# The floor of the attention penalty moves from VectorE, behind its turning, to GpSimd, ahead of it

## The chip, the cores and the metric

The kernel runs on one core of a Trainium2 chip. The time is the device time of one execution in microseconds (us): three runs of the kernel before gave 1181.47, 1183.14 and 1183.23, a median of 1183.14. One more execution was profiled; it took 1179.21 us, of which the profile's span covers 1177.5. The engines are PE (TensorE), DVE (VectorE), ACT (ScalarE), POOL (GpSimd) and SP (SyncE, which issues transfers). Each runs its own instructions in their written order and waits at semaphores for the others.

## The reference

A layer norm, then an attention and a mixture of experts beside it, all added to the stream; then a second layer norm, a second attention and a second mixture of experts. The change lies in the second attention (8 sequences of 512 tokens, 16 heads of 8). Its scores carry the logarithm of a penalty, one 512x512 plane a sequence:

```python
g = sigmoid(hidden @ Wg + bg)
res = (1 - Z_I) * max(1 - Z_I - Z_J, 0) + Z_I * min(1 - Z_I + Z_J, 1)
scope = clip((s - 2) ** (1 - g) + 2 - abs(i - j), 1e-32, 1)
log_pen = log(max(res * scope, 1e-32))
scores = q @ k.T / sqrt(HEAD_DIM) + log_pen
probs = softmax(scores)
```

## The kernel before, in words

The second attention works in 32 groups (8 sequences by 4 groups of 4 heads), each of 8 steps p = 0 to 7. A step scores two heads twice: PE writes one 128x1024 block of raw scores from which VectorE takes a row maximum (L1526, then L1167, for the group two ahead), and one block to which PE adds the folded logs and from which ScalarE takes the exponential (L1562 and L1574, then L898). Both kinds share three pairs of PSUM banks in turn (the ring), so that a scoring matmul waits for the maximum or exponential that last read its pair. On even steps PE also weighs the values (L1608).

Beside the ring there is one bank for everything else, the misc bank. Each user of it on PE first waits until the last one's content has been read (`take_misc`). In step 0 or 1 it holds turned maxima, in step 3 the context, in step 5 a turned block of penalties, in step 7 a projection or the gates' row.

A block of penalties is 128 query rows of one sequence; there are 32 blocks, numbered n. Its way through the engines before the change:

- ScalarE writes three parts u, t, s (`penalty_part`, L778, L781, L785) into the tile `pw`;
- VectorE joins them (`penalty_rows`, L1132 and L1136) into `pw[:, 3]`;
- PE turns the block by four transposes into the misc bank (`turn_penalty`, L1453);
- VectorE reads the bank, puts the floor of 1e-32 on it and writes it to SBUF (`penalty_out`, L1144), which frees the bank;
- ScalarE takes the log (`penalty_log`, L793) and its rounded high half (`penalty_log_hi`, L800);
- GpSimd takes the low half (`penalty_log_lo`, L643), and SP folds both halves into `lp` by transfers.

Blocks 0 to 3 go through before the first group, in the lead-in (the loop's iteration G = -2), one turning in each of the odd steps; there PE also turns the tiles of the normed stream (L1406) and forms gate logits (L1413), and ScalarE copies the turned tiles (L722, L723). Block 4 is turned in step 6 of iteration G = -1. Blocks 5 to 31 go one a group, in the steady part: `penalty_rows` in step 2, the turning in step 5, `penalty_out` in step 6, the log in step 7, the high half in step 0 of the next group. The last four groups have no penalties.

GpSimd's other work in the steady part: it adds the context to the stream (L609, behind `norm_ok`), scales and copies rows for the experts (L568, L545, L551, L557) and sends them by indirect transfers (L589).

The functions that the change touches, and what calls them:

Of the kernel before, what the change touches and what calls it, by code (L numbers as in the profile page):

```python
# [7 lines left out]
ALU = mybir.AluOpType  # L8
ACT = mybir.ActivationFunctionType
# [5 lines left out]
P = 128  # L15
# [37 lines left out]
NORM = (3, 4)  # L53
AV_OUT = (1, 2)
WEIGH_AT = (1, 0)
ROWS_AT, ROWS_OUT = 2, 6


def generic(l, b, g, which):
# [89 lines left out]
def program(nc, io, out):  # L149
    ctx = ExitStack()  # L150
    with ctx:
# [12 lines left out]
        w_blocks = wx[:, :].bitcast(F16).rearrange("p (n s f) -> p n s f", s=2, f=P)  # L164
        big = sb("big", [P, 16 * S])
        context = big[:, 0:NT * D].rearrange("p (t d) -> p t d", t=NT)
        penalty = big[:, 0:KB * S].rearrange("p (k q) -> p k q", k=KB)
        lnf = big[:, KB * S:2 * KB * S].rearrange("p (k q) -> p k q", k=KB)
        qst = sb("qst", [P, 2 * NG, S], F16)
        kst = sb("kst", [P, 2 * NG, S], F16)  # L170
# [319 lines left out]
        def _(pool):  # L490
# [133 lines left out]
            def choose(c):  # L624
# [10 lines left out]
                link(gp.tensor_copy(sidx[:, c, :], picked(slot)))  # L635
                link(gp.tensor_scalar(gate[:, c, :], picked(prob), 1.0 / (W_SCALE * H_SCALE), None, ALU.mult))

            def penalty_log_lo(n):
                at = slice(n % KB * P, (n % KB + 1) * P)
                pool.wait_ge(a["lphi_ok"], n + 1)  # L640
                if n >= KB:
                    pool.wait_ge(a["folded"], 64 * (n // KB))
                gp.tensor_tensor(lp_lo[:, :, at], lnf[:, :, at], lp_hi[:, :, at], ALU.subtract).then_inc(a["lplo_ok"], 1)  # L643

            for n in range(KB):
                penalty_log_lo(n)
            pool.wait_ge(xn_ok[1], B)
            next_stream(0)
# [2 lines left out]
            link(gp.memset(earlier, 1.0))  # L651
            gp.affine_select(out=earlier, in_=earlier, compare_op=ALU.is_gt, fill=0.0,
                             base=0, pattern=[[1, P]], channel_multiplier=-1).then_inc(krow_ok, 1)
            for G in range(GT):
                b, g = divmod(G, NG)
                if b + 1 < B:
                    penalty_log_lo(KB * (b + 1) + g)
                if G > 0:
                    add_context(G - 1)
                if g == 1:  # L660
                    rows_lo(b)
                if b + 1 < B and g == NG - 1:
                    next_stream(b + 1)
                if G == 2:
                    scan()
                elif G == 4:
                    choose(0)
                    choose(1)
                if scatter_at(G) is not None:
                    send_rows(*scatter_at(G))  # L670
# [13 lines left out]
        def _(act):  # L684
# [40 lines left out]
            def attention_scalar(l):  # L725
# [61 lines left out]

                def penalty_log(n):
                    at = slice(n % KB * P, (n % KB + 1) * P)
                    act.wait_ge(a["pen_ok"], n + 1)  # L790
                    if n >= KB:
                        act.wait_ge(a["lplo_ok"], n - KB + 1)
                    nc.scalar.activation(lnf[:, :, at], penalty[:, :, at], ACT.Ln, scale=2.0 ** LN_OFFSET).then_inc(a["ln_ok"], 1)  # L793

                def penalty_log_hi(n):
                    at = slice(n % KB * P, (n % KB + 1) * P)
# [56 lines left out]
                def after_exp(b, g, p):  # L853
                    G = NG * b + g
                    if l == 0 and (G, p) == (8, 0):
                        act.wait_ge(cleared, 5)
                        with nc.allow_non_contiguous_dma(reason="one index per slot"):
                            act.dma_start(rows.ap().rearrange("(k p) w -> p k w", p=P)[:, :, ROW - 1:ROW].bitcast(I32),
                                          spare.unsqueeze(2)).then_inc(d_blank, 16)
                    if p == MAXIMA[l] and G + 1 < GT:  # L860
                        maxima_out(G + 1)
                    if p == AV_OUT[l] and G > 0:
                        averages_out(G - 1)
                    if p in GENERIC[l]:
                        what = generic(l, b, g, GENERIC[l][p])
                        if what is None:
                            pass
                        elif what[0] in ("q", "k"):
                            part_hi(what[1], "qk".index(what[0]), m0[:, :])
                        elif what[0] == "v":  # L870
                            values_out(what[1])
                        elif what[0] == "zrow":
                            gates_row(what[1])
                        elif what[0].startswith("weights"):
                            expert_weights(int(what[0][-1]))
                    if l == 1 and p >= 5:
                        n = KB * (b + 1) + g + 2
                        if n < NT:
                            penalty_part("uts"[p - 5], *divmod(n, KB))
                    if l == 1 and p == NI[1] - 1 and KB * (b + 1) + g + 1 < NT:  # L880
                        penalty_log(KB * (b + 1) + g + 1)
                    if l == 1 and p == 0 and KB * (b + 1) + g < NT:
                        penalty_log_hi(KB * (b + 1) + g)
                    if l == 1 and (b, g, p) == (0, 0, 3):
                        act.wait_ge(g_sub, 1)
                        nc.scalar.activation(gt[:, 1, :, :], gt[:, 1, :, :], ACT.Exp).then_inc(g_exp, 1)
# [89 lines left out]
        def _(dve):  # L976
# [133 lines left out]
            def attention_vector(l):  # L1110
# [25 lines left out]
                    vec.scalar_tensor_tensor(pw[:, 3, :], pw[:, 2, :], 1.0, pw[:, 0, :], ALU.min, ALU.mult  # L1136
                                             ).then_inc(a["penq_ok"], 1)

                def penalty_out(n):
                    b, i = divmod(n, KB)  # L1140
                    dve.wait_ge(a["pent_ps"], n + 1)
                    if b > 0:
                        dve.wait_ge(a["ln_ok"], n - KB + 1)
                    vec.tensor_scalar(penalty[:, :, i * P:(i + 1) * P], m0[:, :].rearrange("p (k q) -> p k q", k=KB),  # L1144
                                      1e-32, None, ALU.max).then_inc(a["pen_ok"], 1)

                def maxima(n):
                    G, p = divmod(n, NI[l])
                    pair, hp = pair_of("M", l, n), p % 2
# [65 lines left out]
                def after_maxima(b, g, p):  # L1215
# [3 lines left out]
                    n = KB * (b + 1) + g + 1  # L1219
                    if l == 1 and p == ROWS_AT and n < NT:  # L1220
                        penalty_rows(n)
                    if l == 1 and p == ROWS_OUT and n < NT:
                        penalty_out(n)
                    at = divmod(NI[l] * G + p - 1, NI[l])
                    if G > 0 and p == 0 or p - 1 in GENERIC[l]:
                        what = generic(l, *divmod(at[0], NG), GENERIC[l].get(at[1], ""))
# [15 lines left out]
                for G in range(-2, GT):  # L1242
                    for p in range(NI[l]):
                        if l == 1 and G == -2:
                            if p + 4 < B:
                                tiles_in(l, p + 4)
                            if p % 2 == 0:
                                penalty_rows(p // 2)
                            else:
                                penalty_out(p // 2)  # L1250
                        if G + 2 < GT:
                            maxima(NI[l] * (G + 2) + p)
                        if G >= 0:
# [1 line left out]
                        elif l == 1 and G == -1:  # L1255
                            if p == 5:
                                penalty_rows(KB)
                            elif p == 7:
                                penalty_out(KB)
                    if G == -2:  # L1260
                        if l == 1:
                            dve.wait_ge(ze_ok, 2)
# [132 lines left out]
        def _(pe):  # L1395
# [20 lines left out]
            def attention_tensor(l):  # L1416
# [31 lines left out]
                def turn_penalty(b, i):  # L1448
                    n = KB * b + i
                    take_misc()  # L1450
                    pe.wait_ge(a["penq_ok"], n + 1)
                    for kb in range(KB):
                        last = transpose(m0[:, kb * P:(kb + 1) * P], pw[:, 3, kb * P:(kb + 1) * P], ident[:, :])  # L1453
                    last.then_inc(a["pent_ps"], 1)
                    taken[0] = (a["pen_ok"], n + 1)

                def turn_maxima(G):
                    take_misc()
# [388 lines left out]
```

## Time and profile before

| what | value |
|---|---|
| three runs | 1181.47, 1183.14, 1183.23 us |
| profiled execution, its span | 1179.21 us, 1177.5 us |
| PE busy | 1028.0 us (87%) |
| DVE busy | 870.9 us (74%) |
| ACT busy | 768.2 us (65%) |
| POOL busy | 449.9 us (38%) |
| PE's part of the chain that ended last | 65% |
| DVE's part of that chain | 22%, of which 13% are maxima (L1167) |

The page gives shares of the whole span, over stages with different limits. The lead-in of the second attention lies at about 470 to 520 us, its groups at 520 to 962 us. A group of the steady part takes 14.7 us. In a row of the timeline the bracket at its end is how long the engine sat idle before the row, and what ended that.

### The profile page before, as it was taken

How to read it: one execution, taken by the hardware profiler on the slowest of the kernel's cores; microseconds unless marked ns; L12 is line 12 of the kernel's file. 1: busy time of each engine (PE TensorE's matmuls, PEld its weight loads, DVE VectorE, ACT ScalarE, POOL GpSimd, SP SyncE). 2: the span in 40 equal slices, each digit the busy share in tenths (PEclk: the TensorE clock that was granted, in tenths of full speed). 3: DMA queues.
4: the chain of work that ended last, by engine and by line, in shares of the span. 5: the costliest groups of instructions: out<-in, count | busy, mean ns of one | idle time of the engine just before them, and what ended most of it. 6: DMA issues, size and time to landing. Idle time of an engine off the chain costs nothing.

```text
span 1177.5 us, 22781 instructions
## 1 busy us (share of the span) xinstructions
PE 1028.0 (87%) x8468; PEld 453.9 (39%) x8468; DVE 870.9 (74%) x1311; ACT 768.2 (65%) x1076; POOL 449.9 (38%) x673
## 2 busy tenths in 40 slices
PE   3788878888877995768989999999999999899996
PEld 2523333333323453622222222222222222698865
DVE  3667767766675597797878888888888761588877
ACT  1146656656556213646768888888888767798885
POOL 2023334433333870130434644242424232177750
PEclk9569999989898897558999999999999999999999
DMA  6302172202200441210110303030303112333335
GB/s 162 124 2 67 35 77 84 85 22 84 84 22 26 131 138 38 88 36 2 36 64 26 111 27 102 19 100 19 100 20 99 26 31 82 111 89 96 90 103 156
DMA packets 98362, 82.85 MB, mean 70 GB/s; under 512 B 22384, under 2 KB 90736, under 8 KB 98256
## 3 DMA queue, kind: packets, MB, share of 16 engines
q1 hardware_dynamic: 78288, 70.92, 20.5%
q0 software_dynamic: 4544, 9.38, 2.4%
q10 hardware_dynamic: 15424, 1.11, 1.5%
q8 instruction: 70, 1.15, 0.4%
q14 instruction: 36, 0.29, 0.1%
HBM read 38.24 MB, written 34.49 MB: 62 GB/s over the span
## 4 chain that ended last, share of the span: by engine, by line
PE 65%; DVE 22%; issue 4%; ACT 3%; POOL 2%; DMA 2%; ACTq 1%; SPq 1%; DVEq 0%
PE av L1608 15%; DVE mx L1167 13%; PE ring L1574 9%; PE ring L1526 7%; PE ring L1562 5%; PE misc L1470 3%; PE ring L1716 3%; PE ring L1774 3%; PE misc L1427 2%; PE ring L1789 2%; POOL routed_y L676 2%; DVE parts L1117 2%; PE misc L1453 2%; PE ring L1750 1%; PE misc L1433 1%
## 5 line engine op out<-in xcount | busy, mean ns | idle before, releaser
L1167 DVE TENSOR_REDUCE mx<-ring 128x2 f32<-128x1024 f32 (+2 forms) x448 | 504.6, 1146 | 141.6 <-PE ring L1526 139.8
L898 ACT ACTIVATE probs<-ring 128x1024 f32<-128x1024 f32 (+1 forms) x448 | 427.1, 963 | 212.0 <-PE ring L1562 110.6
L1608 PE MATMUL av<-probs,wx 128*32 128x512 f32 (+3 forms) x2048 | 237.1, 548 | 2.6 <-ACT av_s L755 1.8
L1562 PE MATMUL ring<-qst,kst 32*128 32x512 f16 (+3 forms) x1024 | 171.1, 353 | 54.9 <-DVE mx L1167 50.8
L530 POOL TENSOR_SCALAR_AFFINE_SELECT probs<-probs 128x256 f32<-128x256 f32 x256 | 101.4, 408 | 262.6 <-ACT probs L898 261.4
L1526 PE MATMUL ring<-kst,qst 32*128 32x128 f16 (+3 forms) x1408 | 172.5, 311 | 6.7 <-DVE mx L1167 6.5
L1574 PE MATMUL ring<-lp,fold 128*64 128x512 f16 x1024 | 163.4, 400 | 0.0
L1526 PEld LDWEIGHTS ring<-kst,qst 32*128 32x128 f16 x1408 | 52.7, 95 | 207.2 <-issue 166.8
L643 POOL TENSOR_TENSOR big<-big,lp_hi 128x512 f16<-128x512 f32 x32 | 37.8, 1181 | 183.0 <-ACT lp_hi L800 182.0
L676 POOL DMA_INDIRECT routed_y<-pw,probs x78 | 87.6, 1123 | 47.5 <-DVE pw L1356 24.7
L1562 PEld LDWEIGHTS ring<-qst,kst 32*128 32x128 f16 x1024 | 43.4, 92 | 110.8 <-DVE mx L1167 96.5
L1608 PEld LDWEIGHTS av<-probs,wx 128*32 128x32 f32 x2048 | 44.8, 111 | 91.7 <-issue 69.0
L609 POOL TENSOR_TENSOR x<-x,big 128x128 f32<-128x128 f32 x32 | 14.5, 452 | 171.1 <-DVE big L1188 171.1
L1179 DVE RECIPROCAL rec<-misc 128x16 f32<-128x16 f32 x64 | 16.2, 253 | 77.5 <-PE misc L1470 77.5
L589 POOL DMA_INDIRECT slot_rows<-w_rows,stats x64 | 63.2, 988 | 19.1 <-issue 14.6
L1789 PE MATMUL ring<-wx,big 128*128 x312 | 57.9, 273 | 2.5 <-DVE big L1341 1.8
L1574 PEld LDWEIGHTS ring<-lp,fold 128*64 128x64 f16 x1024 | 36.4, 109 | 60.4 <-issue 60.4
L1774 PE MATMUL ring<-pw,wx 128*128 128x256 f16 x468 | 57.5, 273 | 0.6 <-issue 0.6
L1303 DVE SCALAR_TENSOR_TENSOR lp<-ring,nb,lp 128x512 f32<-128x512 f32 x64 | 48.0, 750 | 9.5 <-PE ring L1716 6.2
L1341 DVE SCALAR_TENSOR_TENSOR big<-lp,big 128x1024 f16<-128x1024 f32 x39 | 47.4, 1216 | 1.0 <-ACT big L951 1.0
L1774 PEld LDWEIGHTS ring<-pw,wx 128*128 x468 | 45.5, 98 | 6.0 <-issue 1.0
L1470 PEld LDWEIGHTS misc<-ident,av_s 128*128 128x128 f32 x256 | 28.6, 148 | 47.8 <-issue 47.8
(215 smaller groups left out, 1495.9 us busy)
## 6 DMA issues: line engine op xcount, KB each, us to landing
qk_parts<-parts SPq DMA_DIRECT2D x48, 256.0 KB, 2.8
qst<-qk_parts SPq DMA_DIRECT2D x64, 128.0 KB, 2.5
kst<-qk_parts SPq DMA_DIRECT2D x64, 128.0 KB, 2.6
probs<-slot_rows SPq DMA_DIRECT2D x39, 130.0 KB, 2.2
slot_rows<-w_rows SPq DMA_DIRECT2D x26, 193.5 KB, 2.8
weight_halves<-lp SPq DMA_DIRECT2D x8, 512.0 KB, 3.0
lp<-lp_hi SPq DMA_DIRECT2D x16, 256.0 KB, 3.8
lp<-big SPq DMA_DIRECT2D x16, 256.0 KB, 4.4
```

Source lines behind the costliest of these rows:

```text
L530: last = gp.affine_select(out=t, in_=t, compare_op=ALU.is_ge, fill=0.0, base=0, pattern=[[0, 2], [1, P]], channel_multiplier=-1)
L589: gp.indirect_dma_start(rows.ap(), bass.IndirectOffsetOnAxis(ap=sidx[:, c, n:n + 1], axis=0), stage[:, b % 2, t, :], None).then_inc(d_scat ...
L676: gp.indirect_dma_start(routed_y.ap(), bass.IndirectOffsetOnAxis(ap=slot_x[:, 2 * (k % SLOT_PAIRS) + t, D + 1:D + 2].bitcast(I32), axis=0) ...
L898: nc.scalar.activation(dst, src, ACT.Exp, scale=1.0 / (QK_SCALE * QK_SCALE)).then_inc(a["exp_ok"], 1)
L1167: vec.tensor_reduce(dst, src, AX.X, ALU.max).then_inc(a["m_ok"], 1)
L1470: last = transpose(m0[:, qb * P:(qb + 1) * P], av_s[:, qb * P:(qb + 1) * P], ident[:, :])
L1526: return mm(pair[:, h, to], qst[rows[h], i, q], kst[rows[h], i, k], **flags)
L1562: return mm(pair[:, h, to], kst[rows[h], i, k], qst[rows[h], i, q], **flags)
L1574: mm(pair[64 * half:64 * half + 64, h, :], fold[:, :], lp[:, b % 2, half, kb, :], start=False, stop=True).then_inc(a["s_ps"], 1)
L1608: mm(av[32 * j:32 * j + 32, q:q + width], vexp[:, b % 2, kb, HG * g + j, :], t[:, h, at:at + width], start=quad == 0, stop=quad == NI[l] / ...
L1774: last = mm(to, w_blocks[:, bass.ds(first_of[k] + c, 1), hw, :], slot_xT[:, k % 4, hx, :], start=(i == 0), stop=(i == 2))
L1789: last = mm(to, tile_split[:, k % 3, 0, rows_c], both, start=(c == 0), stop=(c == FC - 1))
```

## The change

GpSimd puts the floor on `pw[:, 3]`, in place, before PE turns it (`penalty_floor`, one TENSOR_SCALAR of 128x512 in fp32). PE's turning waits for that (`pen_ok`) where it waited for VectorE's product (`penq_ok`). VectorE's `penalty_out` is gone; ScalarE takes the log straight from the misc bank and thereby frees it (`ln_ok`). In the steady part the log moves from step 7 to step 5, ahead of the part u.

```diff
-ROWS_AT, ROWS_OUT = 2, 6
+ROWS_AT, LOG_AT = 2, 5
...
+            def penalty_floor(n):
+                pool.wait_ge(a["penq_ok"], n + 1)
+                gp.tensor_scalar(pw[:, 3, :], pw[:, 3, :], 1e-32, None, ALU.max).then_inc(a["pen_ok"], 1)
...
+            penalty_floor(0)
             for n in range(KB):
+                if n + 1 < KB:
+                    penalty_floor(n + 1)
                 penalty_log_lo(n)
...
+            penalty_floor(KB)
             for G in range(GT):
                 b, g = divmod(G, NG)
                 if b + 1 < B:
                     penalty_log_lo(KB * (b + 1) + g)
+                    if KB * (b + 1) + g + 1 < NT:
+                        penalty_floor(KB * (b + 1) + g + 1)
...
                 def penalty_log(n):
-                    act.wait_ge(a["pen_ok"], n + 1)
+                    act.wait_ge(a["pent_ps"], n + 1)
...
-                    nc.scalar.activation(lnf[:, :, at], penalty[:, :, at], ACT.Ln, scale=2.0 ** LN_OFFSET).then_inc(a["ln_ok"], 1)
+                    nc.scalar.activation(lnf[:, :, at], m0[:, :].rearrange("p (k q) -> p k q", k=KB), ACT.Ln,
+                                         scale=2.0 ** LN_OFFSET).then_inc(a["ln_ok"], 1)
...
+                    if l == 1 and p == LOG_AT and KB * (b + 1) + g + 1 < NT:
+                        penalty_log(KB * (b + 1) + g + 1)
                     if l == 1 and p >= 5:
...
-                    if l == 1 and p == NI[1] - 1 and KB * (b + 1) + g + 1 < NT:
-                        penalty_log(KB * (b + 1) + g + 1)
...
-                def penalty_out(n):
-                    b, i = divmod(n, KB)
-                    dve.wait_ge(a["pent_ps"], n + 1)
-                    if b > 0:
-                        dve.wait_ge(a["ln_ok"], n - KB + 1)
-                    vec.tensor_scalar(penalty[:, :, i * P:(i + 1) * P], m0[:, :].rearrange("p (k q) -> p k q", k=KB),
-                                      1e-32, None, ALU.max).then_inc(a["pen_ok"], 1)
...
                 def turn_penalty(b, i):
                     n = KB * b + i
                     take_misc()
-                    pe.wait_ge(a["penq_ok"], n + 1)
+                    pe.wait_ge(a["pen_ok"], n + 1)
...
-                    taken[0] = (a["pen_ok"], n + 1)
+                    taken[0] = (a["ln_ok"], n + 1)
```

On GpSimd, in the lead-in between the splitting of the experts' weights (L600, after it L599) and the rows for the experts (L568, after it L567), the low halves (L643, after it L646) stood in a row before:

```order
L600 TENSOR_TENSOR lp<-big,lp 128x8x128 [waits split_ok]
L643 TENSOR_TENSOR big<-big,lp_hi 128x4x128 [waits lphi_ok_1] x4
L568 TENSOR_SCALAR w_rows<-x,lnw 128x128 [waits d_blank,xn_ok1]
L568 TENSOR_SCALAR w_rows<-x,lnw 128x128 x3
L545 TENSOR_SCALAR x<-x,lnw 128x128 [waits chain_gpsimd]
```

The floors (L639) now stand between them; the second floor is ahead of the first low half:

```order
L599 TENSOR_TENSOR lp<-big,lp 128x8x128 [waits split_ok]
L639 TENSOR_SCALAR pw<-pw 128x512 [waits penq_ok_1] x2
L646 TENSOR_TENSOR big<-big,lp_hi 128x4x128 [waits lphi_ok_1]
L639 TENSOR_SCALAR pw<-pw 128x512 [waits penq_ok_1]
L646 TENSOR_TENSOR big<-big,lp_hi 128x4x128 [waits lphi_ok_1]
L639 TENSOR_SCALAR pw<-pw 128x512 [waits penq_ok_1]
L646 TENSOR_TENSOR big<-big,lp_hi 128x4x128 [waits lphi_ok_1] x2
```

Each floor waits for VectorE's product (`penq_ok`); GpSimd gets no other new work there.

On ScalarE, in steps 5 to 0 of a steady group, before, the log (L793, after it L802) stood behind the part s (L785):

```order
L898 ACTIVATE probs<-ring 128x1024 [waits av_ps_1,s_ps_1] x3
L778 ACTIVATE pw<-big 128x512 [waits penq_ok_1,zr_ok_1]
L898 ACTIVATE probs<-ring 128x1024 [waits av_ps_1,s_ps_1]
L781 ACTIVATE pw<-big 128x512
L898 ACTIVATE probs<-ring 128x1024 [waits av_ps_1,s_ps_1]
L732 ACTIVATE parts<-misc,bqk 128x512 [waits spilled_1,qk_ps_1]
L785 ACTIVATE pw<-dist,big 128x512
L793 ACTIVATE big<-big 128x4x128 [waits lplo_ok_1,pen_ok_1]
L898 ACTIVATE probs<-ring 128x1024 [waits av_ps_1,s_ps_1]
```

Now it stands ahead of the part u (L778, after it L787) and waits for PE's transposes:

```order
L908 ACTIVATE probs<-ring 128x1024 [waits av_ps_1,s_ps_1] x3
L802 ACTIVATE big<-misc 128x4x128 [waits lplo_ok_1,pent_ps_1]
L787 ACTIVATE pw<-big 128x512 [waits penq_ok_1,zr_ok_1]
L908 ACTIVATE probs<-ring 128x1024 [waits av_ps_1,s_ps_1]
L790 ACTIVATE pw<-big 128x512
L908 ACTIVATE probs<-ring 128x1024 [waits av_ps_1,s_ps_1]
L741 ACTIVATE parts<-misc,bqk 128x512 [waits spilled_1,qk_ps_1]
L794 ACTIVATE pw<-dist,big 128x512
L908 ACTIVATE probs<-ring 128x1024 [waits av_ps_1,s_ps_1]
```

The exponential of step 6 (L898, after it L908) has one more instruction ahead of it, that of the next group's step 0 one fewer.

## Rows read from the trace of the kernel before

**Rows 1.** Windows: stretch, length, busy PE, PEld, DVE, ACT, POOL; PEclk, DMA share, GB/s
```profile
470.00:520.00 50.00, 33.50 (x149) 24.41 (x149) 39.32 (x73) 27.23 (x47) 12.92 (x17) 0.50 0.27 77
600.00:915.00 315.00, 308.65 (x2345) 93.68 (x2341) 262.90 (x292) 262.10 (x338) 133.48 (x192) 0.99 0.21 61
```

**Rows 2.** Waits, 470 to 560 us, then 560 to 930 us: total us, times, longest
```profile
PE misc L1453 <- DVE pw L1136: 8.3, 4, 3.1
...
PEld ring L1562 <- DVE mx L1167: 27.2, 78, 2.5
```

**Rows 3.** Timeline, first round: start us, us, engine, line, what; idle before <-releaser
```profile
478.80 0.69 DVE L1136 SCALAR_TENSOR_TENSOR pw<-pw 128x512 f32<-128x512 f32 x1
...
479.64 1.09 PE L1453 MATMUL misc<-ident,pw 128*128 128x128 f32 x4 [3.12 <-DVE pw L1136]
...
483.70 1.23 DVE L1167 TENSOR_REDUCE mx<-ring 128x2 f32<-128x1024 f32 x1 [1.45 <-PE ring L1526]
```

**Rows 4.** Timeline, second round, with GpSimd beside VectorE
```profile
485.97 1.65 POOL L643 TENSOR_TENSOR big<-big,lp_hi 128x512 f16<-128x512 f32 x1 [50.81 <-ACT lp_hi L800]
...
486.64 1.52 DVE L1136 SCALAR_TENSOR_TENSOR pw<-pw 128x512 f32<-128x512 f32 x1
...
488.31 1.09 PE L1453 MATMUL misc<-ident,pw 128*128 128x128 f32 x4 [1.59 <-DVE pw L1136]
```

**Rows 5.** Timeline, third and fourth round
```profile
494.28 0.69 DVE L1136 SCALAR_TENSOR_TENSOR pw<-pw 128x512 f32<-128x512 f32 x1
...
495.32 1.12 PE L1453 MATMUL misc<-ident,pw 128*128 128x128 f32 x4
...
502.16 1.09 PE L1453 MATMUL misc<-ident,pw 128*128 128x128 f32 x4 [0.48 <-DVE pw L1136]
```

**Rows 6.** Timeline, between the fourth and the fifth turning
```profile
505.50 0.42 DVE L1046 COPY gt<-av 128x256 f32<-128x256 f32 x1 [0.39 <-ACT big L813]
...
517.13 1.09 PE L1453 MATMUL misc<-ident,pw 128*128 128x128 f32 x4 [3.13 <-DVE pw L1136]
```

**Rows 7.** Groups by form: busy us, mean ns, idle before; GpSimd's, then ScalarE's log
```profile
L597 POOL TENSOR_SCALAR big<-big 128x1024 f32<-128x1024 f32 x4 | 11.1, 2772 | 0.0
L545 POOL TENSOR_SCALAR x<-x,lnw 128x128 f32<-128x128 f32 x32 | 13.9, 445 | 0.8
L538 POOL CAST xsplit<-wx 128x512 f16<-128x512 f32 x8 | 4.9, 610 | 0.0
...
L793 ACT ACTIVATE big<-big 128x512 f32<-128x512 f32 x32 | 19.8, 619 | 3.9 <-DVE big L1144 3.9
```

**Rows 8.** Timeline, the hand-over from VectorE to GpSimd
```profile
708.17 0.29 DVE L1188 TENSOR_TENSOR big<-misc,rec 128x128 f32<-128x128 f32 x1
...
708.54 0.45 POOL L609 TENSOR_TENSOR x<-x,big 128x128 f32<-128x128 f32 x1 [4.66 <-DVE big L1188]
```

**Rows 9.** Timeline, one group of the steady part
```profile
704.67 0.69 DVE L1136 SCALAR_TENSOR_TENSOR pw<-pw 128x512 f32<-128x512 f32 x1
...
709.30 0.66 PE L1453 MATMUL misc<-ident,pw 128*128 128x128 f32 x4
...
709.44 1.02 ACT L898 ACTIVATE probs<-ring 128x1024 f32<-128x1024 f32 x1 [0.85 <-PE ring L1574]
...
711.49 0.68 DVE L1144 TENSOR_SCALAR big<-misc 128x512 f32<-128x512 f32 x1
...
712.49 1.23 DVE L1167 TENSOR_REDUCE mx<-ring 128x2 f32<-128x1024 f32 x1 [0.32 <-PE ring L1526]
...
712.91 1.13 PE L1427 MATMUL misc<-wx,wproj 128*128 128x512 f32 x2
...
713.05 1.02 ACT L898 ACTIVATE probs<-ring 128x1024 f32<-128x1024 f32 x1 [0.15 <-PE ring L1574]
```

**Rows 10.** Timeline, GpSimd's latest subtraction and the turning behind it
```profile
662.12 1.16 POOL L643 TENSOR_TENSOR big<-big,lp_hi 128x512 f16<-128x512 f32 x1
...
665.20 0.66 PE L1453 MATMUL misc<-ident,pw 128*128 128x128 f32 x4
```

More of the change, by code:

```diff
@@ L166, in program @@
         context = big[:, 0:NT * D].rearrange("p (t d) -> p t d", t=NT)
-        penalty = big[:, 0:KB * S].rearrange("p (k q) -> p k q", k=KB)
         lnf = big[:, KB * S:2 * KB * S].rearrange("p (k q) -> p k q", k=KB)
@@ L1221, in after_maxima @@
                         penalty_rows(n)
-                    if l == 1 and p == ROWS_OUT and n < NT:
-                        penalty_out(n)
                     at = divmod(NI[l] * G + p - 1, NI[l])
@@ L1248, in attention_vector @@
                                 penalty_rows(p // 2)
-                            else:
-                                penalty_out(p // 2)
                         if G + 2 < GT:
@@ L1257, in attention_vector @@
                                 penalty_rows(KB)
-                            elif p == 7:
-                                penalty_out(KB)
                     if G == -2:
```

## The prediction

> **What bounds the kernel now.** I read the windows first. In the steady part of the second attention PE is busy 308.65 of 315 us and VectorE 262.90 [rows 1]: PE is the bound, and 0.68 us less on VectorE in each group pays only where PE waits for VectorE at that place. In the lead-in no engine is full: PE 33.5 of 50 us, VectorE 39.3, ScalarE 27.2, at a granted clock of 0.50, that is the 1.2 GHz level [rows 1]. There a chain through all engines sets the time. Then the waits: in the lead-in PE's turning waits for VectorE's product four times, 8.3 us in all [rows 2]. In the steady part PE's load for the exponential's block waits for a maximum, 27.2 us over 25 groups [rows 2]. The timeline shows where: which turning has nothing else ahead of it [rows 3 to 6], and what surrounds VectorE's read-out in a steady group [rows 9].
>
> **The steady part: nothing.** VectorE's read-out starts at 711.49 and takes 0.68; the next maximum starts at 712.49 after 0.32 us idle, waiting for PE [rows 9]. Without the read-out VectorE idles 1.0 instead, and PE is served no earlier. The waits for maxima [rows 2] belong to other steps. The bank: its next user starts at 712.91, and the log that now frees it follows the exponential of 709.44 to 710.46, so it ends near 711.1, earlier than the read-out did (712.17) [rows 9]. The log waits for a turning that runs 709.30 to 709.96 [rows 9], over before the exponential is.
>
> ScalarE: the log's 0.62 us [rows 7] now stand ahead of step 6's exponential, which ends about 0.5 later, near 712.7; what needs it is PE's scoring in the next group's step 0, which comes after the 1.13 us that start at 712.91 [rows 9], so over a microsecond later. By step 0 ScalarE has caught up, because the same work is only in another order and it idled 0.15 before step 7 [rows 9]. The trace has no log that reads PSUM. The exponential reads twice as much of it in 1.02 us [rows 9], so the log lies between half of that, 0.51, and 1.02; I take 0.62, the log's own row at this size. At 1.02 step 6's exponential would end near 713.1, still in time.
>
> GpSimd: the product is ready at 705.36, the floor would end near 706.9, the turning starts at 709.30 [rows 9], so 2.4 us are free. GpSimd has nothing in that place, since it waits for the context until 708.54, idle 4.66 us [rows 8]. The tightest group is the one in which its subtraction runs late, 662.12 to 663.28; a floor behind it ends near 664.8 and the turning is at 665.20 [rows 10]. It holds by 0.4. If this cover went (a floor of 2 us), it would cost 0.1 to 0.2 in one group.
>
> **The floor's own price.** No row shows this form at 512 columns. One-input operations of GpSimd: 445 ns for 128 columns and 2772 for 1024 [rows 7], a slope of 2.60 ns a column; at 512 that gives 445 + 384 x 2.60 = 1443 ns. Lower bound: the conversion of 128x512, 610 ns [rows 7]. Upper bound: the subtraction beside VectorE, 1650 ns [rows 4]. I take 1.44, since both of its rows are the same instruction as the floor. The hand-over from VectorE to GpSimd costs 0.08 (708.46 to 708.54) [rows 8]; that to PE was there before. So a turning that had no slack comes 1.52 later, between 0.69 and 1.73.
>
> The Trainium skill ("GPSIMD Engine Reference", 4.1 Engine selection) says that one-input work runs roughly at line rate on GpSimd. The conversion's row agrees with it, the TENSOR_SCALAR row of 1024 columns does not. By the page the sum below would be the low end, and this is a rival.
>
> **The lead-in: the sum.** Floors stand one behind the other, because each product waits (through ScalarE's tile copies and VectorE's maximum) for what PE issues behind the turning before it.
>
> 1. Block 0: PE waits 3.12 us for the product that ends at 479.49 and turns at 479.64 [rows 3]. All of it moves: +1.52. VectorE's read-out behind it (0.69) is gone, but VectorE idled 1.45 before the next maximum [rows 3], which PE releases: nothing back.
> 2. Block 1: the product took 1.52 us against 0.69 elsewhere, while GpSimd's subtraction ran 485.97 to 487.62 [rows 4, 5]. GpSimd now stands at the second floor, which waits for just this product, so the subtraction can't run beside it: 0.83 come back. 1.52 - 0.83 = +0.69. (PE waited 1.59 here, no slack.)
> 3. Block 2: the product ends at 494.97 and the turning starts at 495.32 [rows 5]. The hand-over takes 0.15, so 0.20 was slack: +1.32.
> 4. Block 3: PE waited 0.48 for the product [rows 5]: +1.52.
> 5. Then VectorE copies the logits; it idled 0.39 for ScalarE before [rows 6], which ScalarE's shorter chain now covers: -0.37.
> 6. Block 4: PE waited 3.13 [rows 6]; GpSimd is through with its rows by then. +1.52.
>
> Sum: 1.52 + 0.69 + 1.32 + 1.52 - 0.37 + 1.52 = 6.20 us. With the floor's ends, each term moves with it: 5 x (0.69 - 1.52) gives 2.05, 5 x (1.73 - 1.52) gives 7.25. Nothing behind gives it back: the groups that follow are PE's.
>
> The second step rests on what the trace shows once, 0.69 becoming 1.52. The Trainium skill ("SBUF — State Buffer", Who interferes with whom) says that a VectorE instruction with two SBUF inputs and a GpSimd one that reads SBUF exclude each other for their whole length. The trace agrees: 487.62 plus 0.54 is 488.16, the product's end. By that rule the steady floors, which run beside maxima out of PSUM, slow nobody.
>
> **Own time and median.** The profiled execution took 1179.21 us (1177.5 and 1.7 around it), 3.9 below the median of the three runs. The sum makes it 1185.4; on the median, 1183.14, it makes 1189.3, which is the prediction.
>
> **The rivals.**
> - *The floor is cheap* (near the 0.61 of the conversion). For it: the same tile size; against: the 2.77 row. Time: 1183.1 + 2.05 = 1185.2. Chance 0.17.
> - *The clock.* The lead-in is at 0.50; the steady part at 0.99 [rows 1]. PE goes up to 2.4 GHz only behind the first dense groups. A lead-in stretched by 6 us could push that rise further than itself. If 5 us of PE's dense work ran at half speed more, that costs 2.5: 1191.8. Nothing in the rows demands it, since what PE does ahead of the rise keeps its pattern. Chance 0.10.
> - *VectorE was the bound after all*, ending on the faster side. It decides where the maximum behind the read-out finds its block ready, that is, where the 0.32 idle [rows 9] is zero: then each of 27 steady groups gives up to 0.68, 18.4 us, bounded by the 27.2 of waits [rows 2]. 1183.1 + 6.2 - 18.4 = 1170.9. The idle speaks against it, and so does PE at 98%. Chance 0.05.
> - *The floor hides* (the change doesn't delay what it says): if PE's waits in the lead-in are only waits for a point set by ScalarE's tile copies, the turnings move without the end. Then 1183. Against: the scoring and the turned tiles stand behind each turning in PE's queue. Chance 0.05.
> - The forecast, 1189.3: 0.63.
>
> **How the numbers follow.** About 0.2% (2.4 us) is what a measurement of this kernel can tell from no change. Slower by more than that: the forecast, the clock, and a little under half of the cheap floor's cases (from 2.05 upward), 0.80. Within it: the rest of the cheap floor and the floor that hides, 0.14. Faster: 0.06. The range from 1184.9 to 1191.9 takes in the cheap floor's time and the clock's and leaves out VectorE's and the hidden floor's.
>
> **What would show it.** The floors as TENSOR_SCALAR of 1.4 to 1.5 us on GpSimd, each begun 0.1 behind the product. The five turnings near 481.2, 490.5, 498.8, 507.2 and 523.3 (if the second attention starts where it did); their waits for GpSimd; block 1's product at 0.69. In the steady part groups of still 14.7 us, VectorE's idle before step 7's maximum at 1.0, no wait of a turning for GpSimd, and 32 read-outs (32 x 0.68 = 21.8 us) less of VectorE's busy time. Wrong would be: groups that got shorter (VectorE was the bound), a turning that waits for GpSimd in the steady part, floors near 0.6, or a lead-in that isn't longer by 6.

## The result, and the profile after

The kernel after took 1185.83 us (median of 20 executions, 1177.79 to 1193.78), the kernel before 1179.77 (20 executions on the same chip, 1174.64 to 1188.32). The ratio is 1.005 [1.003, 1.0069], so the change costs 6.1 us by the medians, and 3.5 to 8.1 by the interval in brackets (95%). The forecast was +6.2; an agreement to a tenth is closer than these executions can show. The ratios in this document compare fast executions alone and the medians take in a few slow ones, and a ratio can be up to 0.3% from the quotient of the medians beside it. The predicted 1189.3 us is 3.5 above the measured median, because 1183.14, the median it started from, was one of three executions only and 3.4 above that of twenty. By the absolute time the rival of the cheap floor (1185.2) lies nearer to 1185.83 than the forecast does; but its +2.05 is below the interval's 3.5, and the floors in the trace are not cheap.

The profiled execution of after took 1191.18 us (span 1189.4), 12.0 more than that of before. 5.3 us of this are not the change: the product of block 0 begins at 484.14, where before it began at 478.80. They lie ahead of the code that the change touches, and go with the granted clock there. Windows of before, then of after:

```profile
100.00:150.00 50.00, 42.92 (x458) 15.67 (x455) 37.53 (x50) 33.13 (x48) 20.26 (x47) 1.00 0.25 64
```
```profile
100.00:150.00 50.00, 44.07 (x431) 15.73 (x427) 34.33 (x47) 29.12 (x43) 18.69 (x43) 0.90 0.21 64
```

In the same 50 us PE got through 458 matmuls at a granted clock of 1.00 and 431 at 0.90. Over the profiled executions of this study the product of block 0 begins anywhere from 469 to 485 us: the earliest, at 469.1 and 472.3, had a granted clock of 0.91 over the first 469 us, the latest three, at 483.8 to 484.8, had 0.88. So every place below is told from its begin, called P: 478.80 before [rows 3], 484.14 after.

The page of after, its busy times and the floor's group:

```profile
PE 1032.8 (87%) x8468; PEld 454.1 (38%) x8468; DVE 851.4 (72%) x1279; ACT 764.2 (64%) x1076; POOL 498.6 (42%) x705
...
L639 POOL TENSOR_SCALAR pw<-pw 128x512 f32<-128x512 f32 x32 | 47.7, 1490 | 129.3 <-DVE pw L1146 129.3
```

VectorE has 19.5 us less (21.8 were forecast), GpSimd 48.7 more, of which 47.7 are the floors at 1490 ns. The windows of the lead-in and the steady part, which answer to [rows 1]:

```profile
470.00:526.00 56.00, 32.95 (x153) 25.22 (x151) 38.61 (x87) 26.48 (x47) 17.89 (x21) 0.54 0.29 85
600.00:921.00 321.00, 312.39 (x2362) 94.19 (x2362) 254.97 (x284) 261.21 (x344) 165.84 (x212) 0.99 0.22 63
```

PE is busy 97% of the steady part and VectorE 79%, where it was 83%. The waits of the lead-in and of the first groups (470 to 566 us), where [rows 2] had PE's turning waiting 8.3 us for VectorE:

```profile
POOL pw L639 <- DVE pw L1146: 74.4, 7, 44.1
...
PE misc L1449 <- POOL pw L639: 15.1, 5, 4.7
```

All five turnings now wait for GpSimd. In 566 to 936 us no wait of a turning for GpSimd is left; GpSimd waits there for the product:

```profile
POOL x L608 <- DVE big L1190: 36.4, 23, 1.6
...
POOL pw L639 <- DVE pw L1146: 54.9, 24, 5.2
```

The timeline of after, lead-in (to be laid beside [rows 3 to 6]): products on VectorE, floors on GpSimd, turnings on PE, and what a floor's neighbours do:

```profile
484.14 0.69 DVE L1146 SCALAR_TENSOR_TENSOR pw<-pw 128x512 f32<-128x512 f32 x1
484.92 1.49 POOL L639 TENSOR_SCALAR pw<-pw 128x512 f32<-128x512 f32 x1 [44.14 <-DVE pw L1146]
...
486.55 1.09 PE L1449 MATMUL misc<-ident,pw 128*128 128x128 f32 x4 [4.70 <-POOL pw L639]
491.52 0.59 ACT L802 ACTIVATE big<-misc 128x512 f32<-128x512 f32 x1
491.75 1.10 DVE L1023 TENSOR_SCALAR probs<-x,lnw 128x128 f32<-128x128 f32 x4
493.55 0.69 DVE L1146 SCALAR_TENSOR_TENSOR pw<-pw 128x512 f32<-128x512 f32 x1
494.32 1.48 POOL L639 TENSOR_SCALAR pw<-pw 128x512 f32<-128x512 f32 x1 [7.92 <-DVE pw L1146]
495.29 2.01 DVE L1023 TENSOR_SCALAR probs<-x,lnw 128x128 f32<-128x128 f32 x4
495.77 1.19 POOL L646 TENSOR_TENSOR big<-big,lp_hi 128x512 f16<-128x512 f32 x1
...
495.95 1.09 PE L1449 MATMUL misc<-ident,pw 128*128 128x128 f32 x4 [2.32 <-POOL pw L639]
...
504.33 1.09 PE L1449 MATMUL misc<-ident,pw 128*128 128x128 f32 x4 [1.30 <-POOL pw L639]
...
512.71 1.09 PE L1449 MATMUL misc<-ident,pw 128*128 128x128 f32 x4 [2.04 <-POOL pw L639]
...
515.17 1.15 POOL L646 TENSOR_TENSOR big<-big,lp_hi 128x512 f16<-128x512 f32 x1 [1.49 <-ACT lp_hi L810]
...
515.55 0.41 DVE L1056 COPY gt<-av 128x256 f32<-128x256 f32 x1
515.88 0.48 DVE L1133 TENSOR_SCALAR big<-big 128x24 f32<-128x24 f32 x1
...
518.52 6.87 DVE L1169 TENSOR_REDUCE mx<-ring 128x2 f32<-128x1024 f32 x6
...
526.87 1.49 POOL L639 TENSOR_SCALAR pw<-pw 128x512 f32<-128x512 f32 x1 [2.88 <-DVE pw L1146]
...
528.50 1.08 PE L1449 MATMUL misc<-ident,pw 128*128 128x128 f32 x4 [4.71 <-POOL pw L639]
```

Each turning starts 0.14 to 0.15 us behind the end of its floor, and each floor 0.08 to 0.10 behind its product: the chain is product, floor, turning. The second product takes 0.69, since GpSimd no longer stands beside it (before: 1.52 [rows 4]). Laid side by side, the turnings, in us counted from P:

| | block 0 | 1 | 2 | 3 | 4 | first adding of folded logs |
|---|---|---|---|---|---|---|
| before | 0.84 | 9.51 | 16.52 | 23.36 | 38.33 | 40.32 |
| after | 2.41 | 11.81 | 20.19 | 28.57 | 44.36 | 46.34 |
| added by this step | +1.57 | +0.73 | +1.37 | +1.54 | +0.82 | 0 |
| forecast | +1.52 | +0.69 | +1.32 | +1.52 | +1.15 | 0 |

The fifth turning is 6.03 later, the first adding of folded logs (L1570) 6.02 later. From the 9th to the 32nd turning, 23 steady groups (one of which takes 22.4 in both kernels, for work that the change doesn't touch), it is 345.85 before and 345.86 after. Between the 5th and the 9th, where the clock rises (after had 0.50 granted in 520 to 540 us and 0.94 in 540 to 560), it is 66.53 before and 65.10 after; over all kernels here this stretch lay between 63.5 and 67.5 with no order in it. From the 32nd turning to the end it is 248.0 before and 249.9 after, over all kernels 247.4 to 249.9. So the 11.9 us between the two spans add up: 5.3 ahead of P, 6.0 in the lead-in, -1.4, 0.0 and 1.9.

A steady group of after, to be laid beside [rows 9]; the turning ahead of it started at 704.59 and the next one is in the rows:

```profile
707.77 1.23 DVE L1169 TENSOR_REDUCE mx<-ring 128x2 f32<-128x1024 f32 x1 [0.91 <-PE ring L1522]
...
714.64 0.69 DVE L1146 SCALAR_TENSOR_TENSOR pw<-pw 128x512 f32<-128x512 f32 x1
...
715.42 1.49 POOL L639 TENSOR_SCALAR pw<-pw 128x512 f32<-128x512 f32 x1 [2.10 <-DVE pw L1146]
...
719.27 0.65 PE L1449 MATMUL misc<-ident,pw 128*128 128x128 f32 x4
...
720.33 0.59 ACT L802 ACTIVATE big<-misc 128x512 f32<-128x512 f32 x1
```

The maximum that stood behind the old read-out starts 3.18 after the turning (707.77 - 704.59), as it did before (712.49 - 709.30 = 3.19 [rows 9]). VectorE sits idle 0.91 where it idled 0.32 and read the bank for 0.68, of which 0.09 lay beside the maximum ahead of it. That row of before:

```profile
710.35 1.23 DVE L1167 TENSOR_REDUCE mx<-ring 128x2 f32<-128x1024 f32 x1 [0.24 <-PE ring L1526]
```

The floor of that group ends at 716.91, 2.4 ahead of the turning. The log out of PSUM takes 0.59.

### The profile page after: what moved, and what is told of

It reads as the page before. It is cut to its first block, busy times and chain, and to the rows that moved or that the text cites. A ratio compares the mean times of both kernels' runs of the same rounds, so it can differ in the third digit from the quotient of the medians.

```text
span 1189.4 us, 22753 instructions
## 1 busy us (share of the span) xinstructions
PE 1032.8 (87%) x8468; PEld 454.1 (38%) x8468; DVE 851.4 (72%) x1279; ACT 764.2 (64%) x1076; POOL 498.6 (42%) x705
## 3 DMA queue, kind: packets, MB, share of 16 engines
q8 instruction: 70, 1.15, 0.4%
## 4 chain that ended last, share of the span: by engine, by line
PE 63%; DVE 21%; issue 4%; ACT 3%; POOL 3%; DMA 3%; ACTq 1%; SPq 1%; DVEq 0%; POOLq 0%
PE av L1604 15%; DVE mx L1169 12%; PE ring L1570 9%; PE ring L1522 7%; PE ring L1558 5%; PE misc L1466 3%; PE ring L1712 3%; PE misc L1423 2%; PE ring L1770 2%; DVE parts L1127 2%; POOL routed_y L685 2%; PE ring L1785 2%; PE misc L1449 2%; PE ring L1746 1%; PE misc L1429 1%
## 5 line engine op out<-in xcount | busy, mean ns | idle before, releaser
L908 ACT ACTIVATE probs<-ring 128x1024 f32<-128x1024 f32 (+1 forms) x448 | 427.7, 964 | 221.9 <-PE ring L1558 115.3
L1570 PE MATMUL ring<-lp,fold 128*64 128x512 f16 x1024 | 162.8, 399 | 0.0
L639 POOL TENSOR_SCALAR pw<-pw 128x512 f32<-128x512 f32 x32 | 47.7, 1490 | 129.3 <-DVE pw L1146 129.3
L646 POOL TENSOR_TENSOR big<-big,lp_hi 128x512 f16<-128x512 f32 x32 | 36.9, 1153 | 96.4 <-ACT lp_hi L810 95.3
L1570 PEld LDWEIGHTS ring<-lp,fold 128*64 128x64 f16 x1024 | 36.4, 109 | 60.3 <-issue 60.3
```

Of the source, the lines that this page charges most:

```text
L908: nc.scalar.activation(dst, src, ACT.Exp, scale=1.0 / (QK_SCALE * QK_SCALE)).then_inc(a["exp_ok"], 1)
L1570: mm(pair[64 * half:64 * half + 64, h, :], fold[:, :], lp[:, b % 2, half, kb, :], start=False, stop=True).then_inc(a["s_ps"], 1)
```

## The experiments

Theory: the 6 us are the floors of the five lead-in turnings, each on the only chain there; the steady part neither gains from VectorE's relief (the read-out that it no longer does) nor loses to GpSimd's load. Rivals: the loss comes from the steady part, or from the clock that rises later; or VectorE's relief does pay and the floors cost more than 6. "Before" is the kernel before on the same chip, in the same batch; "after" in a position is the trace of after above. Positions are in us from P, t5 is the fifth turning. The diffs are against after unless said, and cut to the lines that matter.

### One part alone

**Lead-in as before.** Blocks 0 to 4 go through VectorE's read-out as before, 5 to 31 as after.

```diff
+OLD = set(range(5))
...
             def penalty_floor(n):
+                if n in OLD:
+                    return
...
                     take_misc()
-                    pe.wait_ge(a["pen_ok"], n + 1)
+                    if n in OLD:
+                        pe.wait_ge(a["penq_ok"], n + 1)
+                    else:
+                        pe.wait_ge(a["pen_ok"], n + 1)
```

> Blocks 0 to 4 go the old way (VectorE reads the bank behind the turning and puts the floor there), blocks 5 to 31 the new way. Lead-in theory: the whole loss lies in the five turnings that wait for GpSimd, so from the first product to the fifth turning it takes 38.3 us as before (44.4 in the changed kernel), the groups stay at 14.7 us, and the time is that of before within 0.2%. If the loss lay in the groups (a log out of PSUM, GpSimd beside VectorE), it would stay 0.3 to 0.7% slower than before. If VectorE's relief in the groups pays anything, it would be faster than before.

Measured: 1174.52 us (12 executions) against 1179.33, ratio 0.9985 [0.9951, 1.002]. t5 at 38.33, before's to the hundredth, so the lead-in's loss is gone. 9th to 32nd turning 345.37, within the 344.8 to 346.5 of all kernels but the one with VectorE's floor, and groups of 14.68 to 14.72 as before: nothing of VectorE's 0.68 us in a group shows there as a gain.

**Groups as before.** The same with the sets exchanged.

```diff
+OLD = set(range(5, 32))
```

> The counterpart: blocks 0 to 4 the new way, blocks 5 to 31 the old way. Lead-in theory: 44.4 us from the first product to the fifth turning, groups of 14.7 us, and 6 us (0.5%) slower than before. If the loss lay in the groups, it would be as fast as before.

Measured: 1182.28 us (12) against 1179.33, ratio 1.0039 [1.0013, 1.0066]. t5 at 44.38, first folded logs at 46.36: the whole shift of after, with the steady part's old code. Its interval holds after's ratio. The medians are only 3.0 apart; it is the positions that say that the loss is the lead-in's.

### The dose

**The lead-in's floors twice.**

```diff
                 pool.wait_ge(a["penq_ok"], n + 1)
+                if n in range(5):
+                    link(gp.tensor_scalar(pw[:, 3, :], pw[:, 3, :], 1e-32, None, ALU.max))
                 gp.tensor_scalar(pw[:, 3, :], pw[:, 3, :], 1e-32, None, ALU.max).then_inc(a["pen_ok"], 1)
```

> GpSimd puts the floor on blocks 0 to 4 twice, one instruction behind the other. Lead-in theory: each of the five turnings comes another 1.6 us later (1.49 and the wait between the two), 8 us in all, so 52.4 us from the first product to the fifth turning and 14 us (1.2%) slower than before. If a part of the floor is covered by something (a cheap floor, or waits that would be there anyway), the second one costs more than the first did; if PE's waits there did not set the end, nothing is added.

Measured: 1191.66 us (6) against 1179.33, ratio 1.0104 [1.0055, 1.0153]. t5 at 52.21. One block of its timeline, with both floors (L640, L641):

```profile
492.77 0.69 DVE L1148 SCALAR_TENSOR_TENSOR pw<-pw 128x512 f32<-128x512 f32 x1
493.55 1.48 POOL L640 TENSOR_SCALAR pw<-pw 128x512 f32<-128x512 f32 x1 [7.92 <-DVE pw L1148]
495.11 1.48 POOL L641 TENSOR_SCALAR pw<-pw 128x512 f32<-128x512 f32 x1
...
496.74 1.08 PE L1451 MATMUL misc<-ident,pw 128*128 128x128 f32 x4 [3.89 <-POOL pw L641]
```

A second floor costs its 1.48 and 0.09 between the two, 1.57 in every step (10.97 for 9.40, 9.95 for 8.38 twice, 17.36 for 15.79), 7.85 in all: 44.36 + 7.85 = 52.21. No step absorbs any of it. It also bears on the forecast's second term: with the subtraction already out of the way, the second block's floor costs its full price too.

**The groups' floors twice.** The same for blocks 5 to 31 (`range(5, 32)`).

> The floor twice in blocks 5 to 31 alone. By the rows the second floor ends near 708.5 where the turning starts at 709.30, so the groups stay at 14.7 us; only the group in which GpSimd's subtraction runs late has its turning wait for GpSimd, about 1.2 us, once. Against the changed kernel +1.2 us, against before +7 (0.6%). If the floor has no cover in the groups, or if GpSimd's reading slows VectorE there, each of the 27 groups gets longer, up to 1.6 us, 43 in all.

Measured: 1182.33 us (12) against 1179.33, ratio 1.005 [1.0013, 1.0087]; after's is the same. Of 23 steady groups one took 15.95 and the next 14.41, which leaves +1.0 (1.2 was expected); the others are as in after, but for one at the start of the stretch that took 14.77 for 15.12. The wait, 540 to 940 us:

```profile
PE misc L1451 <- POOL pw L641: 1.2, 1, 1.2
```

That is block 13's turning, the tight group of [rows 10]. So the steady floors have room for one more of their kind in all groups but one.

### No floor at all, and a floor on VectorE

**No pass for the floor.** The part s is cut off at zero (ACT.Relu) and the floor becomes the bias of the log; GpSimd does nothing for it, the turning waits for the product. This differs from the reference's maximum only where the penalty is about as small as 1e-32.

```diff
-                        nc.scalar.activation(pw[:, 2, :], dist[:, lo:lo + S], ACT.Identity,
+                        nc.scalar.activation(pw[:, 2, :], dist[:, lo:lo + S], ACT.Relu,
...
-                                         scale=2.0 ** LN_OFFSET).then_inc(a["ln_ok"], 1)
+                                         bias=lnfloor[:, :], scale=2.0 ** LN_OFFSET).then_inc(a["ln_ok"], 1)
```

> No pass for the floor on any engine: ScalarE forms the part s with a Relu, so that the product is not negative, and the log adds 1e-32 inside as its bias, straight from the misc bank. PE's turnings wait for VectorE's product as before. Lead-in theory: 38.3 us from the first product to the fifth turning, groups of 14.7 us, the time of before within 0.2%, although VectorE has 21.8 us less to do than before and GpSimd 48 less than in the changed kernel. If VectorE's relief were worth anything in the groups, it would be faster than before by up to 18 us.

Measured: 1180.17 us (12) against 1182.87, ratio 0.9978 [0.9953, 1.0003]. The same kernel a second time, on another chip:

> The kernel without a floor pass once more, because its first interval just reached 1: 39.6 us to the first adding of the folded logs, 0.7 less than before, so a ratio of 0.9994 if nothing else in it differs; the 0.9978 of the first time would be scatter. If VectorE's relief pays outside the lead-in, again 0.998.

Measured: 1179.92 us (12) against 1184.36, ratio 0.9977 [0.9949, 1.0005]. t5 is at 37.65 both times. The first four turnings stand within 0.01 of before (0.83, 9.50, 16.51, 23.35), with VectorE's read-out gone from between them. So the read-out was worth nothing ahead of them, and the second product is slow again (the subtraction has come back beside it, 486.65 to 488.23):

```profile
486.65 1.58 POOL L648 TENSOR_TENSOR big<-big,lp_hi 128x512 f16<-128x512 f32 x1 [50.17 <-ACT lp_hi L812]
487.26 1.53 DVE L1148 SCALAR_TENSOR_TENSOR pw<-pw 128x512 f32<-128x512 f32 x1
```

The fifth step is 14.30 for before's 14.97: 0.67 given back with no floor in play.

The ratio came out at 0.998 again, which the second expectation had named as the sign that VectorE's relief pays outside the lead-in. The 0.67 us account for 0.9994, so about 2 us are left over. The traces don't show them as VectorE's relief: from the 9th to the 32nd turning the two executions took 345.50 and 344.76, with groups of 14.67 to 14.72 as before and the difference in the one or two ahead of them. The mean granted clock was 0.921 both times against 0.920 and 0.919 of before, which may hold a part. Where the rest lies stays open.

**The floor behind the product, on VectorE.** GpSimd does nothing.

```diff
-                    vec.scalar_tensor_tensor(pw[:, 3, :], pw[:, 2, :], 1.0, pw[:, 0, :], ALU.min, ALU.mult
-                                             ).then_inc(a["penq_ok"], 1)
+                    link(vec.scalar_tensor_tensor(pw[:, 3, :], pw[:, 2, :], 1.0, pw[:, 0, :], ALU.min, ALU.mult))
+                    vec.tensor_scalar(pw[:, 3, :], pw[:, 3, :], 1e-32, None, ALU.max).then_inc(a["penq_ok"], 1)
```

> VectorE puts the floor on the product ahead of the turning, in place in SBUF, right behind the product; GpSimd does nothing for it, ScalarE logs from the bank. The instruction is not in the traces; 0.35 to 0.7 us by VectorE's nearest rows, plus 0.1 for the wait between. Lead-in: 5 times that less the 0.6 of slack and idle, 1.7 to 3.4 us later than before at the fifth turning. Groups: VectorE's step 2 is on the path (the maximum behind it starts with no idle, and a scoring waits for that maximum), so each of 27 groups gets 0.4 to 0.7 longer: 12 to 20 us in all slower than before (1.0 to 1.7%). A rival that counts busy time only (VectorE is 74% busy, it trades one pass for another) expects no more than the lead-in's part, 2 to 3 us.

Measured: 1193.11 us (6) against 1182.87, ratio 1.0101 [1.0052, 1.015]. The first folded logs are 2.97 later than before, half of after's shift; but a steady group takes 15.14 for 14.68, and the 23 of them 356.34. VectorE's floor, alone and beside GpSimd:

```profile
477.67 0.43 DVE L1148 TENSOR_SCALAR pw<-pw 128x512 f32<-128x512 f32 x1
...
493.67 1.38 POOL L647 TENSOR_TENSOR big<-big,lp_hi 128x512 f16<-128x512 f32 x1 [7.45 <-ACT lp_hi L811]
494.07 1.26 DVE L1148 TENSOR_SCALAR pw<-pw 128x512 f32<-128x512 f32 x1
```

This tells the steady part better than after does: 0.68 us off VectorE behind step 5 gives nothing, 0.43 us onto it in step 2 costs 0.46 in every group. Whether VectorE counts is a matter of the place, not of its 83%.

**GpSimd's low half ahead of the next floor,** in the lead-in.

```diff
             for n in range(KB):
+                penalty_log_lo(n)
                 if n + 1 < KB:
                     penalty_floor(n + 1)
-                penalty_log_lo(n)
```

> The changed kernel with GpSimd's order in the lead-in turned round: the low half of block n ahead of the floor of block n + 1. If the place of the second floor is what gave back the 0.83 us of block 1's product, the product now runs beside a subtraction again (0.5 us later), and the floors of blocks 2 and 3 wait behind subtractions (0.6 and 0.7): 1.8 us more than the changed kernel, 46.2 from the first product to the fifth turning, 8 us slower than before (0.7%). If the order doesn't matter, 44.4 and 6 us.

Measured: 1188.94 us (10) against 1182.87, ratio 1.0057 [1.003, 1.0083]. The folded logs are 2.63 later than in after, more than expected. The second and third rounds:

```profile
488.35 1.67 POOL L646 TENSOR_TENSOR big<-big,lp_hi 128x512 f16<-128x512 f32 x1 [6.45 <-ACT lp_hi L810]
489.04 1.52 DVE L1146 SCALAR_TENSOR_TENSOR pw<-pw 128x512 f32<-128x512 f32 x1
490.66 1.48 POOL L639 TENSOR_SCALAR pw<-pw 128x512 f32<-128x512 f32 x1 [0.64 <-DVE pw L1146]
...
498.26 0.69 DVE L1146 SCALAR_TENSOR_TENSOR pw<-pw 128x512 f32<-128x512 f32 x1
498.58 1.38 POOL L646 TENSOR_TENSOR big<-big,lp_hi 128x512 f16<-128x512 f32 x1 [6.45 <-ACT lp_hi L810]
499.94 1.48 POOL L639 TENSOR_SCALAR pw<-pw 128x512 f32<-128x512 f32 x1
```

In the second round the product takes 1.52 again (+0.84 for the step), which is the 0.83 of step 2. In the third and fourth the product is 0.69, but the subtraction starts 0.4 before it ends and the floor stands behind it: 499.94 for 499.03 (498.95 and the hand-over), +0.90 and +0.89. The two prices are different and happen to be alike.

### A version that beats both

**The turning later in its step.** In the lead-in the turning stands ahead of the tiles' turning and the scoring of its own step; here it stands behind them, and block 4's goes from step 6 to step 7.

```diff
-                    if l == 1 and p % 2 == 1:
-                        turn_penalty(0, p // 2)
...
                             score_max(NI[l] * (G + 2) + p)
+                        if l == 1 and G == -2 and p % 2 == 1:
+                            turn_penalty(0, p // 2)
...
-                        elif l == 1 and G == -1 and p == 6:
+                        elif l == 1 and G == -1 and p == 7:
                             turn_penalty(1, 0)
```

> The changed kernel, with PE's turning of blocks 0 to 3 put behind the tiles, logits and raw scores of its step, and block 4's from step 6 to behind the scores of step 7. Theory: the floor costs because PE's other work stands behind the turning. Behind that work the turning waits for nothing but its own block, the floors lie beside it and most of the 8.3 us that PE waited before the change go too. From the first product to the first adding of the folded logs 40.3 us before, 46.3 changed; here 36 to 38, and the time 2 to 4 us below before (ratio 0.997). If a chain through ScalarE and VectorE sets the lead-in whatever PE's order is, it stays at 46.3 and at 1.005.

Measured: 1178.26 us (12) against 1184.36, ratio 0.9967 [0.994, 0.9994]. First folded logs at 38.43 (36 to 38 was expected), 7.9 earlier than in after and 1.9 earlier than before. The floor is as long as ever; three of five turnings now wait for nothing:

```profile
474.29 0.61 PE L1522 MATMUL ring<-kst,qst 32*128 32x512 f16 x2
474.83 1.11 PE L1449 MATMUL misc<-ident,pw 128*128 128x128 f32 x4
475.74 1.06 PE L1402 MATMUL ring<-ident,probs 128*128 128x128 f32 x4
...
493.37 1.09 PE L1449 MATMUL misc<-ident,pw 128*128 128x128 f32 x4 [1.29 <-POOL pw L639]
```

So more than half of the floor's price (the next experiment has what is left of it) is a matter of PE's order: its in-order queue stood at the turning with the work for VectorE and ScalarE behind it. The kernel before with late turnings was not run, so what the order alone would give it is not shown.

**The same without the floor's pass** (both edits together).

> The same late turnings in the kernel without a floor pass (Relu in the part s, the floor as the log's bias). If the late turning hides the floor, this is hardly quicker than the last one: 35.5 to 37.5 us to the first adding of the folded logs, ratio 0.996. If the floors still stand in a chain, it is 5 to 6 us quicker than the last one.

Measured: 1176.03 us (6) against 1184.36, ratio 0.9917 [0.9886, 0.9948]. First folded logs at 35.63, 2.8 earlier than with the floor: 1.36 in the fourth step (3.10 for 4.46) and 1.46 in the fifth (14.33 for 15.79), the two turnings that still waited. That lies between the two expectations, hardly anything and 5 to 6: with the late turnings a floor pass costs 2.8 us, where with the old order it costs 6.0 against the kernel before and 6.7 against the one without a pass. Its lead-in is 4.7 us shorter than before's, which is 0.9960; what the ratio shows beyond that, the lead-in doesn't explain, and it stays open.

## Why the prediction was right

- **Step 1** (block 0, +1.52): +1.57. The product moved whole; nothing came back. The 0.05 is the floor's price, below.
- **Step 2** (block 1, +1.52 - 0.83): +0.73. The product fell from 1.52 to 0.69 because GpSimd was held at the floor. The experiment with the low half first undoes just that and loses 0.84.
- **Step 3** (block 2, 0.20 of slack): +1.37. **Step 4** (block 3, none): +1.54.
- **Steps 5 and 6** (-0.37 and +1.52, together +1.15): +0.82. The floor is in there with its 1.57, so 0.75 were given back, not 0.37. This is the term that was mis-sized, and the wait that it named was not the one that counts. VectorE's idle 0.39 ahead of the logits' copy is gone, as said, but behind the copy stands a small pass (128x24) that in both kernels ends 0.04 behind GpSimd's fourth subtraction: at 506.57 behind 506.53 before, at 516.36 behind 516.32 after. The rows of before:

```profile
505.38 1.15 POOL L643 TENSOR_TENSOR big<-big,lp_hi 128x512 f16<-128x512 f32 x1 [2.35 <-ACT lp_hi L800]
...
505.85 0.72 DVE L1123 TENSOR_SCALAR big<-big 128x24 f32<-128x24 f32 x1
```

So the way from the fourth turning leads through the log, its high half and the subtraction. To the pass's end it is 4.41 before and 3.65 after, because the log starts 1.13 behind the turning (513.84) where behind VectorE's read-out it started at 1.85 (504.01), and takes 0.60 for 0.63: 0.75 in all. From there to the fifth turning it is 10.56 before and 12.14 after, the floor's price more. The kernel without a floor pass has 3.74 and 10.56: its log takes 0.68, which is why it gives back only 0.67.

- **The floor's price**: 1.44 was taken, 1.49 measured, 0.05 in each of five steps. This, 0.25 too little, went against the 0.38 that the fifth step had too much, so that 6.20 for 6.03 is in part luck. The line through 128 and 1024 columns was right within 4%; the conversion's 0.61 was no guide. The Trainium skill ("GPSIMD Engine Reference", 4.1 Engine selection) would have given the cheap floor with its roughly line rate; the trace decides against it for this instruction.
- **The steady part, zero**: 345.85 and 345.86 over 23 groups. The idle before the maximum was forecast at 1.0 and is 0.91; no turning waits for GpSimd; with the lead-in as before VectorE's relief shortens no steady group. The 1.0 and the 21.8 of VectorE's busy time (measured 19.5) were too high mainly for one reason: the read-out's row of 0.68 overlapped the maximum ahead of it by 0.09 (710.35 + 1.23 = 711.58 against 711.49), which leaves 0.59 of it, 0.32 + 0.59 = 0.91, and 32 x 0.59 = 18.9. The log was taken at 0.62 out of PSUM and takes 0.59.
- **The rivals.** The cheap floor is out by 1.49. VectorE as the bound of the steady part is out by the groups' length. The floor that hides is out by t5, though it was not far: with the turning later in its step three of five do hide. A later rise of the clock: the stretch in which it rises took 65.10 and 66.53, within its scatter of 63.5 to 67.5. A cost of a microsecond there could not be told from that, but the lead-in's 6.03 needs none to meet the measured difference.

## What to carry to other kernels

In a stretch in which no engine is full, look for the in-order queue that all pass through: here each floor put ahead of a wait on it cost its whole length, and three of the five cost nothing once the waiting turning stood behind the work that others need. A stage that moves between engines is priced where its consumer stands (the floor on GpSimd costs 1.5 us in a step of the lead-in and nothing in a steady group), and an engine's relief pays only where something waits for it at that very place (the read-out's 0.7 us came back in the one step in which the log behind it was on the way, and in none of the others). Where single executions scatter by 1%, count positions from an event just ahead of the change: the 6.03 of the trace was known to a few hundredths when the ratio was still good to 2 us.

## What the runs showed of the hardware

- GpSimd's TENSOR_SCALAR on 128x512 in fp32, one input, takes 1483 to 1513 ns over 32 instructions, where VectorE's takes 0.43 alone.
- GpSimd's subtraction delays not only VectorE's product of two SBUF inputs (0.69 to 1.52). VectorE's one-input TENSOR_SCALARs between SBUF tiles are held too: the floor of 128x512 took 1.26 for 0.43 beside it (494.07 in the rows above), and four tiles of L1023 took 2.01 for 1.10 (495.29 and 491.75 in the timeline of after). A pass of 128x24 ended 0.03 to 0.04 behind the subtraction in this place in all twelve traces. I had counted on the product alone. L1023's tiles had slack; VectorE's floor had none (steps 3 and 4 of that kernel grew by 1.10 and 1.26 against before), nor had the small pass. GpSimd's floor does it far less: four tiles of L1023 with half a microsecond of it beside them took 1.18, and 1.55 where floors lay beside them all the while (from 482.57 to 485.62, in the kernel with the lead-in's floors twice).

```profile
485.88 1.18 DVE L1023 TENSOR_SCALAR probs<-x,lnw 128x128 f32<-128x128 f32 x4
```
```profile
483.53 1.55 DVE L1025 TENSOR_SCALAR probs<-x,lnw 128x128 f32<-128x128 f32 x4
484.14 1.48 POOL L641 TENSOR_SCALAR pw<-pw 128x512 f32<-128x512 f32 x1
```

- ScalarE's log of 128x512 took 0.59 to 0.60 out of PSUM and 0.62 out of SBUF [rows 7], and 0.67 to 0.69 out of PSUM with a bias read from a tile.
